# A graph-attention kernel: the edge-counting loop takes two pairs of edge tiles in a body

### Which function is being tuned?

```python
src, dst = edge_index                        # 20000 edges, sorted by dst
h = (x @ W1).reshape(n, heads, out_c)
e = leaky_relu(al_s[src] + al_d[dst], 0.2)
m = segment_max(e, dst)
ex = exp(e - m[dst])
alpha = ex / segment_sum(ex, dst)[dst]
out = segment_sum(h[src] * alpha, dst)
# in the kernel: count[dst, src] = number of edges src -> dst
```

### What does the change do?

The loop over pairs goes in steps of two, with both pairs in one body; where a block's range has an odd number of pairs, the body takes one pair more, whose edges belong to other blocks and count nothing. The padded list of edges is one pair longer for that. In a body ScalarE makes all four Abs before the two Relus. The buffers keep their depth of four pairs, now as two bodies of two. TensorE takes the narrow piece of the columns first, and the sources' one-hots are 1252 columns wide instead of 1280. The three closing passes are one column wide each.

```diff
@@ -22,7 +22,7 @@
 KD = D // P
 HALF = D // 2
 EDGES = 20000
-EP = -(-EDGES // (2 * P))
+EP = -(-EDGES // (2 * P)) + 1
 ET = 2 * EP
 H1 = 8
 C1 = D // H1
@@ -375,14 +375,16 @@
             return semaphore(nc, s, name)
 
         HOTS = 4
+        USED = -(-N // 4) * 4
+        SHARES = ((1024, USED - 1024), (0, 512), (512, 512))
 
         al_src = sb("al_src", [P, H1, N])
         xt_hi = sb("xt_hi", [P, 2, KD, P], F32R)
         counts = sb("counts", [P, NP])
         mask = sb("mask", [P, NP], BF16)
         junk = sb("junk", [P, 2, NP], BF16)
-        one_src = sb("one_src", [P, HOTS, 2, NP], BF16)
-        one_dst = sb("one_dst", [P, HOTS, 2, P], BF16)
+        one_src = sb("one_src", [P, 2, HOTS // 2, 2, NP], BF16)
+        one_dst = sb("one_dst", [P, 2, HOTS // 2, 2, P], BF16)
         away = sb("away", [P, 2, 2, P], BF16)
         zeros = sb("zeros", [P, P], BF16)
         ps_h = ctx.enter_context(nc.psum_tensor("ps_h", [P, 2, 512], F32))
@@ -398,9 +400,9 @@
         mask_out = sem("mask_out")
 
         def edge_tiles(eng, t):
-            first = eng.value_load(s.ranges[0:1, t:t + 1], min_val=0, max_val=EP - 1)
-            end = eng.value_load(s.ranges[0:1, t + NT:t + NT + 1], min_val=1, max_val=EP)
-            return eng.Fori(first, end)
+            first = eng.value_load(s.ranges[0:1, t:t + 1], min_val=0, max_val=EP - 2)
+            end = eng.value_load(s.ranges[0:1, t + NT:t + NT + 1], min_val=1, max_val=EP - 1)
+            return eng.Fori(first, end, 2)
 
         with nc.Block() as block:
             @block.sync
@@ -421,6 +423,8 @@
             def _(act):
                 made = act.alloc_register("made_act")
                 act.reg_mov(made, 0)
+                bodies = act.alloc_register("bodies_act")
+                act.reg_mov(bodies, 0)
 
                 def split_x(t):
                     nc.scalar.activation(xt_hi[:, t % 2], s.x_t[:, t], ACT.Copy).then_inc(xhi_made, 1)
@@ -434,21 +438,28 @@
                         s.count[:, 8:NT, t * P:(t + 1) * P],
                         ps_t[:, 2, 0:2 * P].rearrange("p (b n) -> p b n", n=P), ACT.Copy).then_inc(turned_kept, 1)
 
+                act.sem_inc(dst_made, 2)
                 split_x(0)
                 split_x(1)
                 for t in range(NT):
                     with edge_tiles(act, t) as e:
-                        m = act.snap(made)
+                        m, slot = act.snap(made), bass.ds(act.snap(bodies) % 2, 1)
                         act.wait_ge(onehot_used, m + 1)
-                        for q in range(2):
-                            last = nc.scalar.activation(away[:, m % 2, q, :], s.column[:, t * P:(t + 1) * P],
-                                                        ACT.Abs, bias=s.dst_neg[:, bass.ds(2 * e + q, 1)])
-                        last.then_inc(away_made, 1)
-                        act.wait_ge(away_made, m + 1)
-                        nc.scalar.activation(one_dst[:, m % HOTS].rearrange("p q n -> p (q n)"),
-                                             away[:, m % 2].rearrange("p q n -> p (q n)"),
-                                             ACT.Relu, bias=1.0, scale=-1.0).then_inc(dst_made, 1)
-                        act.reg_add(made, made, 1)
+                        for pair in range(2):
+                            act.wait_ge(dst_made, m + (pair + 1))
+                            for q in range(2):
+                                last = nc.scalar.activation(away[:, pair, q, :], s.column[:, t * P:(t + 1) * P],
+                                                            ACT.Abs, bias=s.dst_neg[:, bass.ds(2 * e + 2 * pair + q, 1)])
+                            last.then_inc(away_made, 1)
+                        for pair in range(2):
+                            act.wait_ge(away_made, m + (pair + 1))
+                            if pair:
+                                act.wait_ge(onehot_used, m + 2)
+                            nc.scalar.activation(one_dst[:, slot, pair].rearrange("p o q n -> p (o q n)"),
+                                                 away[:, pair].rearrange("p q n -> p (q n)"),
+                                                 ACT.Relu, bias=1.0, scale=-1.0).then_inc(dst_made, 1)
+                        act.reg_add(made, made, 2)
+                        act.reg_add(bodies, bodies, 1)
                     if t:
                         keep_turned(t - 1)
                         act.wait_ge(mask_made, t)
@@ -471,16 +482,22 @@
                 nc.vector.memset(zeros[:, :], 0.0).then_inc(zeroed, 1)
                 made = dve.alloc_register("made_dve")
                 dve.reg_mov(made, 0)
+                bodies = dve.alloc_register("bodies_dve")
+                dve.reg_mov(bodies, 0)
 
                 def one_hots(t):
                     with edge_tiles(dve, t) as e:
-                        m = dve.snap(made)
-                        dve.wait_ge(onehot_used, m + 1)
-                        for q in range(2):
-                            last = nc.vector.tensor_scalar(one_src[:, m % HOTS, q, :], s.column[:, :],
-                                                           s.src_f[:, bass.ds(2 * e + q, 1)], None, ALU.is_equal)
-                        last.then_inc(src_made, 1)
-                        dve.reg_add(made, made, 1)
+                        m, slot = dve.snap(made), bass.ds(dve.snap(bodies) % 2, 1)
+                        for pair in range(2):
+                            dve.wait_ge(onehot_used, m + (pair + 1))
+                            for q in range(2):
+                                last = nc.vector.tensor_scalar(
+                                    one_src[:, slot, pair, q, 0:USED].rearrange("p o n -> p (o n)"),
+                                    s.column[:, 0:USED], s.src_f[:, bass.ds(2 * e + 2 * pair + q, 1)], None,
+                                    ALU.is_equal)
+                            last.then_inc(src_made, 1)
+                        dve.reg_add(made, made, 2)
+                        dve.reg_add(bodies, bodies, 1)
 
                 def largest(t):
 
@@ -518,6 +535,8 @@
                 pe.wait_ge(zeroed, 1)
                 made = pe.alloc_register("made_pe")
                 pe.reg_mov(made, 0)
+                bodies = pe.alloc_register("bodies_pe")
+                pe.reg_mov(bodies, 0)
                 for t in range(NT):
                     if t:
                         pe.wait_ge(counts_kept, t)
@@ -525,19 +544,21 @@
                         nc.tensor.matmul(ps_c[:, c, 0:width], zeros[:, :], zeros[:, 0:1].broadcast_to([P, width]),
                                          start=True, stop=False)
                     with edge_tiles(pe, t) as e:
-                        m = pe.snap(made)
-                        pe.wait_ge(dst_made, m + 1)
-                        pe.wait_ge(src_made, m + 1)
-                        for q in range(2):
-                            for c, (at, width) in enumerate(PARTS):
-                                last = nc.tensor.matmul(ps_c[:, c, 0:width], one_dst[:, m % HOTS, q, :],
-                                                        one_src[:, m % HOTS, q, at:at + width],
-                                                        start=False, stop=False)
-                        last.then_inc(onehot_used, 1)
-                        pe.reg_add(made, made, 1)
-                    for c, (at, width) in enumerate(PARTS):
-                        last = nc.tensor.matmul(ps_c[:, c, 0:width], zeros[:, :], zeros[:, 0:1].broadcast_to([P, width]),
-                                                start=False, stop=True)
+                        m, slot = pe.snap(made), bass.ds(pe.snap(bodies) % 2, 1)
+                        for pair in range(2):
+                            pe.wait_ge(dst_made, m + (pair + 3))
+                            pe.wait_ge(src_made, m + (pair + 1))
+                            for q in range(2):
+                                for at, width in SHARES:
+                                    last = nc.tensor.matmul(ps_c[:, at // 512, 0:width],
+                                                            one_dst[:, slot, pair, q, :].rearrange("p o n -> p (o n)"),
+                                                            one_src[:, slot, pair, q, at:at + width]
+                                                            .rearrange("p o n -> p (o n)"), start=False, stop=False)
+                            last.then_inc(onehot_used, 1)
+                        pe.reg_add(made, made, 2)
+                        pe.reg_add(bodies, bodies, 1)
+                    for c in range(3):
+                        last = nc.tensor.matmul(ps_c[:, c, 0:1], zeros[:, :], zeros[:, 0:1], start=False, stop=True)
                     last.then_inc(counted, 1)
                     pe.wait_ge(xlo_made, t + 1)
                     if t:
```

### What does the profiler show before the change?

The page is one execution under the profiler, slowest core; times in us unless marked ns, Lnnn a source line. Parts: engine busy times, 40 slices in busy tenths (PEclk is TensorE's granted clock), DMA queues, the critical chain, the costliest instruction groups (busy, mean ns, idle before and its releaser), DMA issues. The chain is left out here.

```text
span 1615.7 us, 29856 instructions
## 1 busy us (share of the span) xinstructions
PE 1381.6 (86%) x7578; PEld 1133.4 (70%) x7589; DVE 1119.6 (69%) x1707; ACT 740.4 (46%) x1133; POOL 506.7 (31%) x553
## 2 busy tenths in 40 slices
PE   6888888587777759889954999999999999989996
PEld 4555555443322228889954999999999999888886
DVE  5489989699999977858875456444454645676772
ACT  3465565154444533522214455444454545555662
POOL 1000000003333410032322455455554545554453
PEclk9999999689999988999977999999999999999998
DMA  4300000431221214243458888777778877999874
GB/s 161 129 17 9 17 17 17 134 135 57 69 89 62 71 41 130 74 119 101 124 142 267 219 226 219 178 168 168 166 206 189 211 188 167 238 257 270 232 159 86
DMA packets 100578, 223.42 MB, mean 138 GB/s; under 512 B 15084, under 2 KB 54252, under 8 KB 100408
## 3 DMA queue, kind: packets, MB, share of 16 engines
q1 hardware_dynamic: 77592, 142.31, 26.9%
q0 software_dynamic: 22160, 78.22, 23.9%
q10 hardware_dynamic: 784, 2.36, 0.4%
HBM read 163.17 MB, written 55.75 MB: 135 GB/s over the span
## 5 line engine op out<-in xcount | busy, mean ns | idle before, releaser
L902 PE MATMUL ps_o<-prob,h_head 128*97 128x512 f32 (+1 forms) x480 | 190.3, 536 | 52.8 <-DVE prob L843 52.8
L1917 POOL DMA_INDIRECT out_nodes<-y,to_index x92 | 163.6, 1779 | 200.7 <-DMA out_nodes<-y,to_index 151.0
L2057 DVE TENSOR_TENSOR e_xt_lo<-ps_xt,e_xt_hi 128x768 fp32r<-128x768 f32 x92 | 88.1, 958 | 162.9 <-ACT e_xt_hi L2005 161.9
L2179 PE MATMUL ps_h<-e_hi,e_xt_hi 128*128 (+1 forms) x546 | 195.6, 358 | 2.4 <-DVE e_xt_lo L2057 1.7
L2158 PE MATMUL ps_y<-e_hi,e_ht_hi 128*128 (+1 forms) x546 | 192.4, 352 | 2.0 <-DVE e_ht_lo L2097 2.0
L902 PEld LDWEIGHTS ps_o<-prob,h_head 128*97 128x97 f32 x480 | 74.4, 167 | 168.9 <-issue 88.7
L2179 PE MATMUL ps_h<-e_lo,e_xt_hi 128*128 (+1 forms) x546 | 185.8, 340 | 0.0
L2179 PE MATMUL ps_h<-e_hi,e_xt_lo 128*128 (+1 forms) x546 | 185.5, 340 | 0.0
L2158 PE MATMUL ps_y<-e_hi,e_ht_lo 128*128 (+1 forms) x546 | 185.0, 339 | 0.0
L2158 PE MATMUL ps_y<-e_lo,e_ht_hi 128*128 (+1 forms) x546 | 184.7, 338 | 0.0
L2069 DVE TENSOR_TENSOR e_lo<-raw,e_hi (+1 forms) x192 | 177.9, 952 | 8.5 <-ACT e_hi L2013 8.5
(11 more groups left out here) (312 smaller groups left out, 2994.6 us busy)
## 6 DMA issues: line engine op xcount, KB each, us to landing
raw<-in_ew SPq DMA_DIRECT2D x192, 384.0 KB, 5.6
w_room<-rel_dram SPq DMA_DIRECT2D x16, 640.0 KB, 5.0
b_all<-in_eb SPq DMA_DIRECT2D x32, 192.0 KB, 6.4
al_src<-al_dram SPq DMA_DIRECT2D x1, 5000.0 KB, 14.5
xs<-in_x SPq DMA_DIRECT2D x5, 768.0 KB, 12.2
x_in_t<-in_x SPq DMA_DIRECT2D x10, 384.0 KB, 3.6
out_nodes<-x SPq DMA_DIRECT2D x10, 384.0 KB, 4.1
table<-xf SPq DMA_DIRECT2D x10, 384.0 KB, 2.6
```

Source lines behind the costliest of these rows:

```text
L902: turn = nc.tensor.matmul(ps_o[u][0:C1 + 1, c, 0:WID[c]], h_head[:, u, t, :], prob[:, t % 2, 512 * c:512 * c + WID[c]], start=(t == 0), st ...
L1917: nc.gpsimd.indirect_dma_start(out, bass.IndirectOffsetOnAxis(to_index[:, w:w + 1], 0), y[:, w, :], None, bounds_check=ROWS - 1, compute_o ...
L2057: nc.vector.tensor_tensor(xt_lo[:, :, :].rearrange("p (b k) n -> p b (k n)", b=2), ps_x[:, :, 0:HALF], xt_hi[:, :, :].bitcast(F32).rearran ...
L2179: summed = nc.tensor.matmul(ps_h[:, 0:HID], a, b[:, bass.ds(e % 2, 1), c * HID:(c + 1) * HID] .rearrange("p o m -> p (o m)"), start=(c == ...
```

### How fast was the old version?

| what | value |
|---|---|
| median of 3 runs | 1621.28 us (1618.4 to 1624.25) |
| profiled execution, time | 1617.82 us |
| profiled execution, span | 1615.7 us |
| TensorE busy | 1381.6 us, 86% |
| VectorE busy | 1119.6 us, 69% |
| ScalarE busy | 740.4 us, 46% |
| mean granted clock | 0.95 |
| the counting loop's matmuls (line 533) | first at 58.8 us, last at 282.8 us |

### Did it help?

The kernel needs nearly the same time, 0.38% less.

| | before | changed |
|---|---|---|
| median of 18 runs | 1621.36 us | 1614.72 us |
| lowest to highest | 1613.51 to 1625.02 us | 1609.98 to 1619.80 us |
| ratio, 95% interval | | 0.9962, 0.995 to 0.9975 |
| profiled execution: time, span | 1617.82, 1615.7 us | 1616.07, 1614.3 us |
| counting stage in that execution | 247.37 us | 240.48 us |

What follows compares the result with a forecast made beforehand. Block starts were taken as bound by a ring through TensorE and ScalarE, with VectorE capping the gain: about -1.0 us for each of seven nine-pair blocks, -2.5, -2.4 and -0.5 us elsewhere, -12 us, hence 1609.5 us, range 1603 to 1618.

Steps and rivals of the forecast that it cites:

- A body takes 2.5 us, one turn saved in each.: TensorE's counting loop: two pairs take twice about 1.05 us of streaming plus one turn of about 0.4 us, partly hidden.
- The strongest way to the other side: If 0.48 us belongs to each pair, not the loop's turn: body 3.05 us, time near 1633 us; slower given 0.09.
- Eight ranges are odd, 96 pairs in 48 bodies.: Counting stage: eight blocks have odd pair counts, so 88 pairs become 96, eight of them empty.
- Two more Abs ahead of the first Relu, +0.35 us.: ScalarE's start of a block: two extra Abs delay the first Relu by 0.35 us, half of 0.69 us.
- The closing passes give back 0.4 us a block.: TensorE's end of a block: the closing passes, 0.71 us before, give back about 0.4 us.
- VectorE caps a block, I take 22.6 us.: VectorE's ten pairs plus x_lo, mask and maxima need 22.3 us, 22.6 with start gaps, against a block's 23.6 us.
- the 1.0 us forecast: Gain for each of seven blocks of nine pairs: about 1.0 us under VectorE's cap, where the ring alone gave 1.4.
- The barrier hands it on whole.: Behind the counting stage: the barrier passes the stage's whole gain of 12 us on to the launch time.

### Why the likeliest time was missed, though the direction was right

The forecast was 1609.5 us within 1603 to 1618, by -12 us in the counting stage; the medians moved from 1621.36 to 1614.72 us, ratio 0.9962 (0.995 to 0.9975), and the stage by -6.9 us, from 247.37 to 240.48. The main cause of the gain is the saved turns of the loop on TensorE; the main cause of its being little over half the forecast is TensorE's clock, which fell to half in four blocks behind idle times of 2.1 to 2.9 us and so made VectorE, which sets the distance of the blocks, wait for its buffers. With those idle times filled, 3.2 us of the missing 5 came back.

- *A body takes 2.5 us, one turn saved in each.* Right in kind, slightly small: 2.57 to 2.58 us, against 2 x 1.54 us before. The second pair follows the first with no break: twelve matmuls take 2.31 us where six took 1.24, so a pair adds 1.07 us, and the 0.5 us between that and the old period of 1.54 us were the turn, not each pair's waits and registers. With the loop alone changed, all small parts undone, the stage took 239.24 us: -8.1 us, with 96 pairs in place of 88. The strongest way to the other side, a body of 3.05 us, is refuted.
- *Eight ranges are odd, 96 pairs in 48 bodies.* Right: 576 matmuls, six a pair.
- *Two more Abs ahead of the first Relu, +0.35 us.* Right: 0.87 us became 1.19.
- *The closing passes give back 0.4 us a block.* Right only where TensorE and ScalarE set the distance. With the three small parts alone (narrow closing passes among them), in the kernel of one pair a body, the stage was 4.0 us shorter. In the changed kernel with the closing passes wide again it took 240.34 us against 240.48: nothing. Of the 0.5 us that they save in a block, 0.25 us shorten it while the clock stays up (22.76 against 23.0 us) and the rest becomes idle time ahead of the next loop, 2.1 us where it was 1.9, and 2.5 to 2.9 us once a block has been slow. Of the clock that this costs no term of the sum spoke.
- *VectorE caps a block, I take 22.6 us.* This is the step that failed. The cap is real, but it was taken as a constant, from busy rows alone. VectorE also waits for buffers, which come back as fast as TensorE's clock lets them. At the full clock a block took 22.75 to 22.78 us; in the four blocks where the granted clock fell to 0.50 for three to four microseconds it took 23.53 to 23.68. By VectorE's starts, with blocks numbered from 0: of the six blocks of nine pairs from block 2 on, two gained the 1.0 us forecast (block 2, 1.4 us, and block 8, 1.1 us, and in both the kernel before had itself lost the clock), block 3, at full clock in both kernels, gained 0.5 us, and blocks 4 to 6 gained 0.02 to 0.18 us; block 7, of ten pairs, gained 1.6 us for 2.5. With nine passes of zeros in the gap, the clock stayed up in blocks 2 to 9 and the stage took 237.29 us, -10.1 us against before and -3.2 against the changed kernel; the launch's ratio was 0.9918 (0.9886 to 0.995, four executions), an interval that just meets the changed kernel's at 0.995.
- *The barrier hands it on whole.* Consistent with the runs: 6.9 us less in the stage, 6.2 us less by the ratio. For the other kernels too the stage's gain lies within the ratio's interval.

The terms of the forecast add up to -12.4 us, rounded to -12. What is still open from -10.1 to there can be read from the kernel with the gap filled: its blocks 2 to 8, 22.9 us apart on average where 22.6 was taken, gained 7.4 us for 8.5, blocks 0 and 1 gained 2.7 us together for 3.4, and the last block gained nothing for 0.5. VectorE makes one pair more there; that this is the reason was not tested.

What is not settled: the counts of falls (blocks from 2 on in which the granted clock went to 0.50), and the lengths of the stage, are of one execution each. The mean granted clock of every execution, though it covers the whole launch, points the same way: with two pairs in a body it was 0.942 to 0.951 in the changed kernel, 0.940 to 0.948 with old pieces and narrow closing passes and 0.937 to 0.947 with `x_lo` made on GpSimd, but 0.946 to 0.954 with wide closing passes, 0.950 to 0.956 with the loop alone changed and 0.953 to 0.954 with the gap filled. Of the kernels with two pairs in a body, the three with a gap of 1.9 us or less had no fall from block 2 on; the three with narrow closing passes and an open gap had four, five and six. But the kernels with one pair in a body had two and one, with gaps near 1.5 us, and the changed kernel kept its clock in blocks 2, 3 and 9 behind 2.1 us and in block 8 behind 2.87 us. The gap's length alone is not the rule. The four falls of the changed kernel came 23.9 us apart while its loops began 23.5 to 23.7 us apart; a part of chance in which block is hit was not ruled out. Nor was it tried whether VectorE, really relieved, would bring the block under 22.7 us.

The Trainium skill, page "TensorE: Matmul & The Clock Gate", section "HAM oscillation — how this bites in real kernels", tells of a kernel in which the array waits between bursts of matmuls, restarts each burst at half clock, and pays for it anew in every pass. This trace agrees that the cost recurs, with 0.57 as the mean over 4 us in each of four blocks, and with 1.00 in them once the wait was filled; but it recurred in four of eight blocks and not in all, and each time after the burst had begun.

### What carries over to other kernels?

Unrolling a short loop body on TensorE pays what its turn costs, even with some empty work taken on to make the counts even; look for matmuls that run without a break inside the body to tell the turn from the waits. When a second engine stands within 1 us of the bound, much of what more is taken off the first becomes idle time, and with idle time ahead of a burst of matmuls its clock may be lower, as in four blocks here behind 2.1 to 2.9 us: read the granted clock in the windows behind each gap before counting on it. If the gap can't be closed, harmless passes that fill it are worth a try; here nine passes of zeros a block took 3.2 us off the stage.

### What did the runs show of the hardware?

- Taking 0.5 us of work off TensorE in each block could cost more than it gave: in the kernel with two pairs in a body, the old pieces and 1280 columns, the stage took 239.24 us with wide closing passes and 242.57 us with narrow ones, and the launch 0.9931 (0.9908 to 0.9954) and 0.9987 (0.9969 to 1.0005) of the time before; the clock fell in none and in six of the blocks from 2 on. With the narrow piece first and 1252 columns the same step made no difference (0.9967 and 0.9962).
- A fall need not lengthen TensorE's loop: in block 5 of the changed kernel all sixty matmuls took 12.64 us without a break, though the clock was at 0.50 for three to four microseconds of it. At the full clock five bodies take 12.6 us (four periods of 2.57 and a last 2.31 us), with an idle time of 0.26 us between them, which is gone in block 5. The fall cost TensorE's loop next to nothing and VectorE 0.8 us (23.53 against 22.76), as its buffers came back late in the first half.
- A subtraction of 128 x 768 elements with two inputs on GpSimd, 2.0 us, held up sixteen of VectorE's one-input compares (int16 to bfloat16) by 1.5 us. The Trainium skill, page "SBUF — State Buffer", section "Who interferes with whom", has a port pair shared by the two engines, held by one instruction for its whole length while the other waits. The 1.5 us lost beside 2.0 us agree with a block rather than a slight slowing.
